# Self-attention: where the identity is cast, how the split of q and k is stored and laid out, and where the warming matmuls stand

**Profile.** The page is one execution under the profiler, slowest core; times in us unless marked ns, Lnnn a source line. Parts: engine busy times, 40 slices in busy tenths (PEclk is TensorE's granted clock), DMA queues, the critical chain, the costliest instruction groups (busy, mean ns, idle before and its releaser), DMA issues.

```text
span 2107.4 us, 46811 instructions
## 1 busy us (share of the span) xinstructions
PE 1964.4 (93%) x19020; PEld 1159.9 (55%) x19020; DVE 1525.9 (72%) x1744; ACT 1311.2 (62%) x1857; POOL 995.1 (47%) x722
## 2 busy tenths in 40 slices
PE   6499887779999999999999999999999999999996
PEld 3122133356666666666666666666666666666663
DVE  4599526477877778777877787777877787778762
ACT  3077764456666667666766676666766676667662
POOL 7000004165656555555555565555555565556540
PEclk9599998899999999999999999999999999999998
DMA  4320000044334344333443344533444333343330
GB/s 112 75 54 11 2 32 5 26 121 112 96 101 108 104 127 121 101 99 101 126 113 99 99 111 121 131 93 92 119 121 121 99 89 102 101 117 104 98 104 23
DMA packets 102453, 194.55 MB, mean 92 GB/s; under 512 B 12480, under 2 KB 32448, under 8 KB 102112
## 3 DMA queue, kind: packets, MB, share of 16 engines
q1 hardware_dynamic: 102240, 191.56, 34.6%
HBM read 123.77 MB, written 54.66 MB: 85 GB/s over the span
## 4 chain that ended last, share of the span: by engine, by line
PE 76%; ACT 2%; issue 1%; POOL 1%; DVE 0%; DMA 0%; SPq 0%; ACTq 0%; POOLq 0%
PE ps L1297 16%; PE ps L1372 9%; PE ps L1327 8%; PE ps L1349 8%; PE ps L1382 8%; PE ps L1306 8%; PE ps L1401 6%; PE ps L1360 4%; PE ps L1337 4%; PE ps L1411 3%; PE ps L1322 2%; ACT l_v_tok L1463 1%; PE ps L1389 1%; POOL l_rot L1270 0%; POOL l_rot L1273 0%
## 5 line engine op out<-in xcount | busy, mean ns | idle before, releaser
L1270 POOL TENSOR_TENSOR l_rot<-l_rot,l_rot_s 128x1024 f32<-128x1024 f32 x192 | 455.3, 2371 | 1.0 <-DVE l_rot_s L1614 1.0
L1259 POOL COPY l_kb<-l_kb 128x512 f32<-128x512 f32 x95 | 63.1, 664 | 683.7 <-ACT l_kb L1497 683.7
L1273 POOL TENSOR_TENSOR l_rot<-l_rot,l_norms 128x1024 f32<-128x1024 f32 x192 | 365.2, 1902 | 15.0
L1602 DVE TENSOR_TENSOR l_rot<-ps,l_tab_c 128x1024 f32<-128x1024 f32 x192 | 234.9, 1223 | 164.6 <-ACT l_sq L1471 164.6
L1471 ACT ACTIVATE l_sq<-ps 128x1024 f32<-128x1024 f32 x192 | 196.8, 1025 | 204.5 <-PE ps L1297 201.9
L1614 DVE TENSOR_TENSOR l_rot_s<-ps,l_tab_s 128x512 f32<-128x512 f32 x384 | 245.3, 680 | 0.0
L1593 DVE TENSOR_REDUCE l_norms<-l_sq 128x16 f32<-128x1024 f32 x192 | 232.0, 1208 | 0.0
L1297 PE MATMUL ps<-l_wqkv,xsT 128*128 128x512 f32 x384 | 185.2, 606 | 18.2 <-ACT l_v_tok L1463 15.7
L1497 ACT ACTIVATE l_kb<-ps 64x1024 f32<-64x1024 f32 x192 | 195.7, 1019 | 1.1
L1349 PE MATMUL ps<-l_vb,l_pT 128*32 128x128 f32 x6144 | 188.6, 274 | 2.8 <-ACT l_pT L1463 1.4
L1327 PE MATMUL ps<-l_kb,l_qT 128*32 128x128 f32 x6144 | 187.6, 274 | 0.0
(11 more groups left out here) (172 smaller groups left out, 3170.6 us busy)
## 6 DMA issues: line engine op xcount, KB each, us to landing
l_vb<-v_scratch SPq DMA_DIRECT2D x336, 256.0 KB, 4.5
v_scratch<-l_v_tok SPq DMA_DIRECT2D x96, 512.0 KB, 4.8
l_vb<-v_scratch SPq DMA_DIRECT2D x48, 192.0 KB, 3.1
xsT<-xT SPq DMA_DIRECT2D x48, 135.8 KB, 2.5
stack<-scratch SPq DMA_DIRECT2D x96, 64.0 KB
l_xf<-xT SPq DMA_DIRECT2D x48, 128.0 KB, 2.3
l_wqkv_odd<-wqkv SPq DMA_DIRECT2D x9, 512.0 KB, 6.5
scratch<-parts SPq DMA_DIRECT2D x4, 768.0 KB, 3.7
```

Source lines behind the costliest of these rows:

```text
L1270: nc.gpsimd.tensor_tensor(rot[:, t % 2, n], rot[:, t % 2, n], rot_s[:, n], ALU.add).then_inc(added, 1)
L1273: nc.gpsimd.tensor_tensor(rot[:, t % 2, n], rot[:, t % 2, n], norms[:, t % 2, n, :, None].broadcast_to([P, HEADS, DH]), ALU.mult).then_inc ...
L1602: nc.vector.tensor_tensor(rot[:, t % 2, 1 - r], slot(name, t).rearrange("p n (h d) -> p (n h) d", d=DH), tab_c[:, 1 - r, t % TILES, None, ...
```

**Starting point.**

| what | before |
|---|---|
| median of 3 runs (lowest to highest) | 2113.87 us (2107.86 to 2125.06) |
| profiled execution, its own time | 2109.2 us |
| its span | 2107.4 us |
| TensorE busy | 1964.4 us (93%) |
| VectorE busy | 1525.9 us (72%) |
| ScalarE busy | 1311.2 us (62%) |
| GpSimd busy | 995.1 us (47%) |
| mean granted TensorE clock | 0.971 |

**Computes.**

```python
def attn(x, Wq, Wk, Wv, Wo):              # 16 heads of 8
    q, k, v = (proj(W) for W in (Wq, Wk, Wv))
    q, k = _apply_rope(q, k, cos, sin)
    scores = jnp.einsum('bhqd,bhkd->bhqk', q, k) / jnp.sqrt(jnp.float32(dk))
    out = jnp.einsum('bhqk,bhkd->bhqd', jax.nn.softmax(scores, axis=-1), v)
    return out.transpose(0, 2, 1, 3).reshape(B, S, D) @ Wo.T

x = x + attn(_layernorm(x), Wq, Wk, Wv, Wo)
x = x + xattn(_layernorm(x), ctx_512, ...)
x = x + ffn(_layernorm(x), ...)           # six layers
```

**Change tried.** The identity is cast to bf16 on GpSimd before its additions instead of after them, and TensorE waits for it at the first transpose instead of before the first matmul. Each of the three parts of a batch is stored by a transfer of its own, with a semaphore for each part; every row of the layout still takes one transfer, 24 in a batch, now ordered by part. The layouts of batches 2 and 3 are issued in two pieces, on either side of a half batch's transfers of maxima. 48 matmuls for maxima run ahead instead of 52, and each of the five warming matmuls stands behind one of the last five pairs of them, with no wait at the end. Among the scores the maxima stand in pairs, their two halves of the partitions swapped, and the values of a batch's last group come after the next batch's first scores.

```diff
-Q_PARTS = [(0, 3, 0, True), (3, 2, 1, True), (5, 1, 2, True)]
-K_PARTS = [(0, 3, 0, False), (3, 2, 0, False), (5, 1, 0, False)]
+Q_ROWS = [(0, 1, 2), (3, 4), (5,)]
+K_ROWS = [(0, 3, 5), (1, 4), (2,)]
...
         sp.wait_ge(minus_ones_set, 1)
-        lay_out(sp, 0)
-        lay_out(sp, 1)
+        for b in range(2):
+            store(sp, b)
+            for part in range(3):
+                lay_out(sp, b, part)
...
+        sp.wait_ge(hi_ready, b + 1)
+        sp.dma_start(scratch[b, :, 0], parts[:, b % 2, 0]).then_inc(stored[0], 16)
+        sp.wait_ge(mid_ready, b + 1)
+        sp.dma_start(scratch[b, :, 1], parts[:, b % 2, 1]).then_inc(stored[1], 16)
         sp.wait_ge(lo_ready[b], 1)
-        sp.dma_start(scratch[b], parts[:, b % 2]).then_inc(stored[b], 16)
-        sp.wait_ge(stored[b], 16)
...
+        sp.dma_start(scratch[b, :, 2], parts[:, b % 2, 2]).then_inc(stored[2], 16)
+
+    def lay_out(sp, b, part):
+
+        sp.wait_ge(stored[part], 16 * (b + 1))
+        for qk, rows in enumerate((Q_ROWS, K_ROWS)):
             for parity in range(2):
                 src = scratch[b].rearrange("(c a r) s k t -> a s r k c t", a=2, r=DK)[parity]
...
+                for row in rows[part]:
+                    a = parity * 64 + row * DK
+                    sp.dma_start(stack[a:a + DK, b, qk, :, :], src[part, :, qk]).then_inc(laid_sems[b], 16)
...
         pool.wait_ge(c_ld, 32)
+        nc.gpsimd.tensor_copy(identb[:, :], ident).then_inc(id_ready, 1)
...
         def high(b):
             if b >= 2:
-                act.wait_ge(stored[b - 2], 16)
+                for part in range(3):
+                    act.wait_ge(stored[part], 16 * (b - 1))
...
-    AHEAD = NM + 20
+    AHEAD = NM + 16
...
             if half in (1, 3):
-                lay_out(sp, 2 + half // 2)
+                store(sp, 2 + half // 2)
+                lay_out(sp, 2 + half // 2, 0)
+            if half in (2, 4):
+                lay_out(sp, 1 + half // 2, 1)
+                lay_out(sp, 1 + half // 2, 2)
...
     def tensor(pe):
-        pe.wait_ge(id_ready, 1)
-
         def max_scores(half, n):
-            b, c, i, parity = half // 2, 4 * (half % 2) + n // 8, n // 2 % TILES, n % 2
+            b, c, i, parity = half // 2, 4 * (half % 2) + n // 8, n // 2 % TILES, 1 - n % 2
...
+            if half == 0:
+                pe.wait_ge(id_ready, 1)
...
-        stream(0, AHEAD)
-
-
-        for _ in range(WARM_UP):
-            w = nc.tensor.matmul(ps[:, 7, :], ident, env["xT"][:, 0, PAD:], start=True, stop=True)
-        w.then_inc(warm, 1)
-        pe.wait_ge(warm, 1)
-        for b in range(BATCH):
-            for k in range(NU // 4):
-                for j in range(4):
-                    scores(b, 4 * k + j)
-                    m = AHEAD + b * NU + 4 * k + j
-                    stream(m, m + 1)
-                if k >= 1:
-                    values(b, k - 1)
-            values(b, NU // 4 - 1)
+        stream(0, AHEAD - 2 * WARM_UP)
+        for n in range(WARM_UP):
+            m = AHEAD - 2 * (WARM_UP - n)
+            stream(m, m + 2)
+            nc.tensor.matmul(ps[:, 7, :], ident, env["xT"][:, 0, PAD:], start=True, stop=True)
+        for n in range(BATCH * NU // 4):
+            b, k = divmod(n, NU // 4)
+            m = AHEAD + 4 * n
+            scores(b, 4 * k)
+            stream(m, m + 2)
+            scores(b, 4 * k + 1)
+            scores(b, 4 * k + 2)
+            stream(m + 2, m + 4)
+            scores(b, 4 * k + 3)
+            if n >= 1:
+                values(*divmod(n - 1, NU // 4))
+        values(BATCH - 1, NU // 4 - 1)
```

More of the change, by code:

```diff
@@ L104, in self_attention @@
         probs = sb("probs", [P, RING, SEQ])
+        identb = sb("identb", [P, P], BF16)
+        id_ready = env["sem"]("a_ident_ready")
         with ExitStack() as inner:
             project, laid, parts_done = project_parts(env, inner, x, wat, w_attn, consts, cst, scratch, stack, vaug,
-                                                      probs, outs)
-            softmax = softmax_values(env, inner, stack, vaug, probs, outs, max_scratch, laid, parts_done)
+                                                      probs, outs, identb, id_ready)
+            softmax = softmax_values(env, inner, stack, vaug, probs, outs, max_scratch, laid, parts_done, identb,
+                                     id_ready)
             with nc.Block() as block:
@@ L114, in _ @@
                     project["sync"](sp)
-                    softmax["sync"](sp, project["lay_out"])
+                    softmax["sync"](sp, project["store"], project["lay_out"])
                 @block.gpsimd
@@ L119, in _ @@
                     project["gpsimd"](pool)
-                    softmax["gpsimd"](pool)
                 @block.tensor
@@ L136, in self_attention, with project_parts @@
         attention_out(env, wat, outs)
-def project_parts(env, stack_of, x, wat, w_attn, consts, cst, scratch, stack, vaug, probs, outs):
+def project_parts(env, stack_of, x, wat, w_attn, consts, cst, scratch, stack, vaug, probs, outs, identb,
+                  id_ready):
     nc, sem, ps, const, ident, mean_w = (env[k] for k in ("nc", "sem", "ps", "const", "ident", "mean_w"))
@@ L167, in project_parts @@
     lo_ready = [sem(f"a_lo{b}") for b in range(BATCH)]
-    stored = [sem(f"a_stored{b}") for b in range(BATCH)]
+    stored = [sem(f"a_stored{part}") for part in range(3)]
     minus_ones_set = sem("a_minus_ones_set")
     laid_sems = [sem(f"a_laid_out{b}") for b in range(BATCH)]
-    laid_count = 16 * (2 + 2 * sum(copies for table in (Q_PARTS, K_PARTS) for _, copies, _, _ in table))
+    laid_count = 16 * (2 + 2 * sum(len(rows) for rows in Q_ROWS + K_ROWS))
     xv = x.rearrange("(t p) d -> p t d", p=P)
@@ L185, in sync, with store @@
         sp.wait_ge(minus_ones_set, 1)
-        lay_out(sp, 0)
-        lay_out(sp, 1)
+        for b in range(2):
+            store(sp, b)
+            for part in range(3):
+                lay_out(sp, b, part)
         sp.wait_ge(c_ld, 32)
-    def lay_out(sp, b):
+    def store(sp, b):
         sp.wait_ge(stack_zeroed[b], 1)
@@ L196, in lay_out @@
                          minus1[:, None, :].broadcast_to([2, PAIRS, SEQ])).then_inc(laid_sems[b], 16)
+        sp.wait_ge(hi_ready, b + 1)
+        sp.dma_start(scratch[b, :, 0], parts[:, b % 2, 0]).then_inc(stored[0], 16)
+        sp.wait_ge(mid_ready, b + 1)
+        sp.dma_start(scratch[b, :, 1], parts[:, b % 2, 1]).then_inc(stored[1], 16)
         sp.wait_ge(lo_ready[b], 1)
-        sp.dma_start(scratch[b], parts[:, b % 2]).then_inc(stored[b], 16)
-        sp.wait_ge(stored[b], 16)
-        for qk, table in enumerate((Q_PARTS, K_PARTS)):
+        sp.dma_start(scratch[b, :, 2], parts[:, b % 2, 2]).then_inc(stored[2], 16)
+    def lay_out(sp, b, part):
+        sp.wait_ge(stored[part], 16 * (b + 1))
+        for qk, rows in enumerate((Q_ROWS, K_ROWS)):
             for parity in range(2):
                 src = scratch[b].rearrange("(c a r) s k t -> a s r k c t", a=2, r=DK)[parity]
[L204 to L208, removed]
+                for row in rows[part]:
+                    a = parity * 64 + row * DK
+                    sp.dma_start(stack[a:a + DK, b, qk, :, :], src[part, :, qk]).then_inc(laid_sems[b], 16)
     def gpsimd(pool):
@@ L412, in vector, with softmax_values @@
             sines(b)
-    return (dict(sync=sync, lay_out=lay_out, gpsimd=gpsimd, tensor=tensor, scalar=scalar, vector=vector),
+    return (dict(sync=sync, store=store, lay_out=lay_out, gpsimd=gpsimd, tensor=tensor, scalar=scalar, vector=vector),
             [(laid, laid_count) for laid in laid_sems], lo_ready[BATCH - 1])
-def softmax_values(env, stack_of, stack, vaug, probs, outs, max_scratch, parts_laid, parts_done):
+def softmax_values(env, stack_of, stack, vaug, probs, outs, max_scratch, parts_laid, parts_done, identb, id_ready):
     nc, sem, ps, ident = (env[k] for k in ("nc", "sem", "ps", "ident"))
@@ L426, in softmax_values @@
     mrows = sb("mrows", [2 * NM, P], BF16)
-    identb = sb("identb", [P, P], BF16)
-    id_ready, warm = sem("b_ident_ready"), sem("b_warm")
     m_ready, m_read = sem("b_max_scores_ready"), sem("b_max_scores_read")
@@ L442, in softmax_values, with sync @@
     slot_of = {event: n for n, event in enumerate(order)}
-    AHEAD = NM + 20
+    AHEAD = NM + 16
     def rows(h):
         return slice(64 * (h % 2), 64 * (h % 2) + 64)
-    def sync(sp, lay_out):
+    def sync(sp, store, lay_out):
         for half in range(HALVES):
             if half in (1, 3):
-                lay_out(sp, 2 + half // 2)
+                store(sp, 2 + half // 2)
[3 more added lines that the diff above has]
+                lay_out(sp, 1 + half // 2, 2)
             b, h = divmod(half, 2)
@@ L477, in max_scores @@
                                  stack[rows(h), b, 1, c, :], start=True, stop=True)
-            if parity:
+            if n % 2:
                 m.then_inc(m_ready, 1)
@@ L546, in scalar @@
```

(9 more changed lines are left out.)

**After the run.** The kernel now needs 1.5% less time.

| what | before | after |
|---|---|---|
| median of 4 runs each (lowest to highest) | 2119.47 us (2107.86 to 2134.58) | 2090.96 us (2088.22 to 2095.78) |
| profiled execution, its own time | 2109.2 us | 2089.65 us |
| its span | 2107.4 us | 2087.8 us |
| mean granted TensorE clock | 0.971 | 0.976 |

The ratio after to before is 0.9851, 95% interval 0.9816 to 0.9887; in a second comparison (10 runs of after, 19 of before) it was 0.9907, 0.9876 to 0.9939. The two spans differ by 19.6 us, the medians of the first comparison by 28.5 us: executions of one and the same kernel differ by some 15 us, and the last two experiment sections trace this in the main to how long TensorE's clock stays at half at the end of the score stage.

What follows compares the result with a forecast made beforehand. It took the first maxima to be held by the identity cast and the main stretch to be nearly full on TensorE and VectorE. -13 - 4 - 6 = -23 us, from 2113.9 to 2091 us; 2079 to 2104 us, 8 in 10.

Steps and rivals of the forecast that it cites:

- The gate: Before the first maxima: TensorE stands still 22.3 us, released by GpSimd's identity cast, needed only by the first transpose.
- the landing: Batch 0's layout, in the kernel before: its transfers were put as complete at about 55.5 us.
- The start: Beginning of the self-attention stage: first maxima near 53 us instead of 66.1 us, -13 us.
- The step that failed: Batch 0's layout: traffic at some 90 GB/s, read from the kernel before, used to time the first maxima near 53 us.
- The earlier issue: Batch 0's layout: with single stores it can be issued at about 34.2 us instead of 37.07 us.
- The warming: First maxima to first score: two pairs fewer ahead (-2.3 us) and warming matmuls run while VectorE reduces; -4 us in all.
- The score loop: Main stretch of scores: nearly full, so regrouping gives little; with the drains at batch ends gone, -6 us, an estimate.
- the three drains at batch ends: Score stage, ends of batches: their removal was counted within the estimated -6 us, beside little from regrouping.
- the two mis-sized terms: Self-attention stage: -13 us for earlier first maxima and -4 us for fewer pairs ahead and overlapped warming matmuls.
- The strongest way to the other side: First 50 us of scores: broken-up warming matmuls no longer lift the clock, about 2130 us; slower by over 1%: 0.05.

Runs made afterwards that it cites:

- the last two experiment sections: The kernel after, unchanged, run again: median 2093.55 us; and the kernel before with two unread matmuls ahead of the last transpose of maxima: median 2110.58 us.

**Why the prediction came out right in the time, and what was wrong within it.**

The main cause. The change shortens the self-attention stage by three gains of nearly the same size. In the two traces the first maxima start at 59.55 instead of 66.10 us (-6.55), the stretch from them to the first score takes 30.37 instead of 37.13 us (-6.76), and the scores from there to the last outputs take 167.8 instead of 174.3 us (-6.5). That is 19.8 us, against 19.6 us between the spans; the rest of the kernel takes 1829.9 and 1830.1 us. None of them alone is the result: as ratios of the time to that of the kernel before, the early cast alone gave 0.9949, the interleaved warming alone 0.9968, the new score loop alone 0.9960, the whole change 0.9851 and, measured again, 0.9907.

The gate was named rightly. The prediction said that the first maxima waited for the cast of the identity, which they did not need. With the cast moved and nothing else, they started at 54.71 us instead of 66.10, released by the layout transfers; the prediction's estimate of the landing was 55.5 us. That run's layout happened to be issued 1.4 us earlier than in the kernel before, so the cast is worth some 10 us.

The start was mis-sized: -13 us predicted, -6.55 measured. The prediction let the layout, the 24 transfers that bring batch 0's parts into place, be issued 3 us earlier and land as long after its issue as before. The step that failed is the one that carried the layout's rate, about 90 GB/s in the trace before, over to the kernel after. There it moved at 66 to 69 GB/s, and from its issue to the first maxima 25.6 us passed instead of the 19.0 us seen with the cast alone. The earlier issue itself is right: 33.98 instead of 37.07 us, where I had put 34.2. It is also worth its price: with the three parts in one store again, at the same low rate, the maxima started at 62.61 us, 3.06 us later. What makes the layout slow is open. In five traces with the old store and order it moved at 86 to 101 GB/s on the mean of 40 to 46 us, in three with single stores and the order by parts at 69; this alone would point to the change. But it was as slow with one store and the order by parts (68), and with the store and order of before (71; 25.5 us to the first maxima), both on another chip, from which there is no trace of the kernel before. And in two executions of the kernel after the layout of batch 1 moved once at about 90 and once at 59 to 76 GB/s, so the kernel alone does not set the rate. The Trainium skill's page "DMA: Bandwidth & Descriptors", section "Why a DMA increments its semaphore by 16 and not by 1", says that a transfer uses the largest number of engines, up to 16, that divides the slowest dimension of both its sides, which is 8 here. The traces agree: in the fast and in the slow layout the DMA view shows the 16 engines busy for 5 tenths of most slices. That does not tell the two rates apart.

The warming was mis-sized the other way: -4 us predicted, -6.76 measured. The prediction took 2.3 us for two pairs of maxima fewer ahead, and only 1.7 us for hiding the five warming matmuls, 7.33 us before, beside VectorE's reductions, because a round of a pair and a warming matmul would be longer than a reduction of 1.14 us. It is, but at full clock by little: a round takes 1.38 us. In the trace after, only the first warming matmul runs at half clock (2.07 us); from the second on they take 1.12 to 1.19 us, so that six pairs and five warming matmuls take 81.15 to 89.92 us, 8.8 us, where eight pairs and then five warming matmuls took 87.71 to 103.23 us, 15.5 us. Of the gain two pairs are 2.3 us, and 4.5 us is the overlap, in which the five warming matmuls themselves take 6.6 us instead of 7.33.

The score loop was right in the sum, -6 us predicted and -6.5 measured, but not in the reason. The prediction said that regrouping scores and maxima could give little, because TensorE and VectorE were both nearly full, and put the -6 us down to the three drains at batch ends. The drains, where ScalarE stood idle 1.48 instead of 0.54 us, account for three times 0.94, 2.8 us, as an estimate from those waits. The regrouping gives about 3 us: a group of four scores, four maxima and four values went from 2.61 to 2.39 us, as scores and maxima on opposite halves of the partitions run side by side. TensorE's busy time in 120 to 140 us fell from 19.36 to 18.39 us, and VectorE, at 19.43 us, now bounds the loop, so that a batch of 16 groups, drain included, gained 1.9 us (43.36 to 41.48) and not 16 times 0.22; half of the 1.9 us is the drain, and the other half, over three batches and a quarter with maxima, makes the 3 us, an estimate. About 1 us of the -6.5 is not the change at all but the clock at the end of the stage: after the last maxima one group more ran at half clock in the trace before, at 3.69 instead of 2.39 us.

What the prediction passed over: the later layouts in pieces, which it gave no term. They are what lets the rest keep its gains. With the warming alone the score stretch up to the last maxima grew from 137.8 to 147.5 us, mostly because scores waited for maxima whose transfers stood behind 24 layout transfers; with the loop alone the stretch stayed at 137.7 us, as one such wait cost the 3.7 us that the faster groups had gained; with everything but the stores and pieces TensorE waited 4.5 us in one place and the stretch took 139.9 us, against 134.4 us in the kernel after. With the pieces (and the order by parts) kept and the three stores put back into one it was 134.4 us too, on the same chip as the 139.9, so it is not the single stores that do it.

That 2091 us was met almost exactly is partly luck: the two mis-sized terms lean against each other, and the medians of the first comparison differ by 9 us more than the traces. Most of those 9 us belong, by the clocks on record, to the clock after the last maxima. TensorE pauses there 1.95 us in the kernel before, its clock goes to half (1.2 GHz), and a group without maxima then takes 3.69 us instead of 2.39. In some executions the clock is back at full within 10 us, in others it stays at half for most of the last 12 groups: the stretch from the last maxima to the last outputs took 36.5 us in the trace of before and 50.9 us, in the same loop, in a kernel with the cast moved and the single stores and pieces. Of 69 executions of the kernel before 22 took at most 2110.5 us, at a mean granted clock of 0.970 to 0.977, and 47 more than 2112, at 0.959 to 0.971; of 14 of the kernel after, 10 lay at or below 2095.8 us (0.970 to 0.977) and 4 between 2098.7 and 2104.4 (0.967 to 0.969). So the profiled execution of before was one of its better ones, the medians set mostly executions with a long stay at half against mostly executions with a short one, and like compared with like in one round the change is worth 16 to 17 us by the means of the groups, not 23. With the pause filled by two matmuls all ten executions of the kernel before lay between 2104.1 and 2114.2 us, at 0.970 to 0.976. The strongest way to the other side that the prediction named, warming that no longer lifts the clock, did not come about: from 90 to 140 us the granted clock was 1.00. Why the kernel after stays at half clock there less often is not settled.

**What to carry to other kernels.**

Look at what the named releaser itself waits for: here a cast nobody needed yet stood behind a store, and moving it alone brought the matmuls that waited for it forward by some 10 us. When a stage gets faster, small transfers that it waits for must not stand behind large lumps that it does not; split the lump around them, or the gain comes back as a wait. Where a pause at a stage's end lets the clock fall, read several executions before taking one trace for the kernel.

**What the runs showed of the hardware.**

- The same 24 layout transfers, 1.5 MB, took 19.0 us from issue to use in one kernel and 25.5 to 25.9 us in five profiled runs of four others. In two executions of one kernel the layout of batch 1 moved at about 90 and at 59 to 76 GB/s. What sets the rate is not shown.
- From a 16 KB store of maxima to the reads that wait for it 7.7 us passed where the store stood behind 24 layout transfers, and 1.7 us where it did not.
- After a pause of 1.95 us the granted clock was at half (1.2 GHz). In one execution it was back at full within the next 10 us, in another with the same loop it stayed at half from 240 to 270 us and beyond, and a group went on at 3.69 instead of 2.39 us. The Trainium skill's page "TensorE: Matmul & The Clock Gate", section "What's actually happening", says that the default state is throttled and that activity releases it. The traces agree that it falls at a pause; that the same code gets it back early or late was not expected.
